# Routing each group of tokens inside the latent-value stage, with expert rows scattered to one region per expert

### What does this kernel compute?

```python
h = _rmsnorm(x, rms_weight)                 # x is the layer-normalised stream
ht = h.reshape(-1, d)                       # 4096 x 512
logits = ht @ router_w                      # 8 experts
probs = jax.nn.softmax(logits, axis=-1)
topv, topi = jax.lax.top_k(probs, K)        # K = 2
topv = topv / jnp.sum(topv, axis=-1, keepdims=True)
w_dense = jnp.zeros((t, e), ht.dtype).at[jnp.arange(t)[:, None], topi].set(topv)
g = jnp.einsum('td,edf->tef', ht, w_gate)   # F = 256
u = jnp.einsum('td,edf->tef', ht, w_up)
eo = jnp.einsum('tef,efd->ted', jax.nn.silu(g) * u, w_down)
moe = jnp.einsum('te,ted->td', w_dense, eo)
sh = jax.nn.silu(ht @ sw_gate) * (ht @ sw_up) @ sw_down
return (moe + sh).reshape(b, s, d)
```

### What was edited?

Stage 3 now picks the two experts of each token group by group (on DVE), counts ranks by two small matmuls, and keeps running fill marks of eight regions, one per expert, each of 4224 rows in DRAM. Each row of h is widened by four words (token number, first choice, the two shares) and is scattered by POOL to the regions of its two experts: eight indirect DMAs for a group, in place of one plain store. Stage 3 also loads one quarter of one expert's gate and up weights for each tile of tokens, splits it on ACT and DVE, and stores both parts in DRAM (wx). The residual is now loaded tile by tile into two buffers, the router's two padded weight tiles share one. The expert stage scatters the last group, fills the unused rows after each region's end, makes small tables of tiles, loads the split weights expert by expert, and loads each tile's rows with a plain DMA from ACT's queue, whose row number is read from a register. Token number and share of a row come out of the row. The table has 71 tiles. An add waits for the adds of other experts but may run beside one of its own.

```diff
-NTE = T * TOPK // P + E
+NTE = T * TOPK // P + E - 1
+REGION = T + P
+HX = H + 4
+HX_TOKEN, HX_FIRST, HX_SECOND_SHARE, HX_LEAD = range(H, HX)
...
# latent_values, sync
-            def h_store(g):
-                sp.wait_ge(s["hn"], (g + 2) * TG)
-                sp.dma_start(group_of(h_v, g), h[:, :, :]).then_inc(s["h_out"], 16)
+            def expert_part(n):
...
+                sp.dma_start(wx_raw[:, :], src).then_inc(s["wx_in"], 16)
+            def expert_store(g, t, ahead):
+                sp.wait_ge(s["wx_lo"], g * TG + t + 1)
...
+                for part, dram in zip(wx, wx_dram):
...
+                    sp.dma_start(dst[:, t, :], part[:, :].bitcast(F32)).then_inc(s["wx_out"], 16)
+                if ahead:
+                    sp.wait_ge(s["wx_out"], (g * TG + t + 1) * 32)
+                    settle(sp, s["settled_sp"])
+                    expert_part(g * TG + t + 1)
...
# latent_values, gpsimd
+            def scatter(g):
+                pool.wait_ge(s["routed"], g + 2)
+                settle(pool, s["settled_pool"])
+                for t in range(TG):
+                    for k in range(TOPK):
+                        nc.gpsimd.indirect_dma_start(
+                            hx_dram, bass.IndirectOffsetOnAxis(ap=slot_i[:, k, t:t + 1], axis=0), h[:, t, :], None
+                        ).then_inc(s["scattered"], 16)
             copy(0)
             with pool.Fori(1, G) as g:
+                scatter(g - 1)
                 copy(g)
...
# latent_values, scalar
             def normalise(g):
-                act.wait_ge(s["h_out"], g * 16 + 16)
+                    act.wait_ge(s["scattered"], g * TG * TOPK * 16)
...
+            def leads(g):
+                act.wait_ge(s["lead_in"], g + 1)
+                nc.scalar.activation(h[:, :, HX_LEAD], lead[:, :], ACT.Tanh, scale=0.5).then_inc(s["lead_out"], 1)
+            def expert_high(g, t):
+                act.wait_ge(s["wx_in"], (g * TG + t + 1) * 16)
+                nc.scalar.activation(wx[0][:, :], wx_raw[:, :], ACT.Copy, scale=rms_w[:, t:t + 1]).then_inc(s["wx_hi"], 1)
...
# latent_values, vector
+            def pick(step, k, src, out):
+                step(nc.vector.tensor_reduce(top[:, k, :], src, AX.X, ALU.max))
+                step(nc.vector.tensor_tensor(same[:, :, :], src, spread(top[:, k, :]), ALU.is_equal))
+                step(nc.vector.tensor_tensor(same[:, :, :], same[:, :, :], orders, ALU.mult))
+                step(nc.vector.tensor_reduce(out, same[:, :, :], AX.X, ALU.max))
+                step(nc.vector.tensor_tensor(hot[:, k], orders, spread(out), ALU.is_equal))
+            def slots(g):
+                step = route_chain(g, 11)
+                dve.wait_ge(s["rank_mm"], g + 1)
...
+                for t in range(TG):
+                    step(nc.vector.tensor_tensor(filled[:, t + 1, :], filled[:, t, :], total[:, t, :], ALU.add))
...
+                nc.vector.tensor_copy(slot_i[:, :, :], top[:, :, :]).then_inc(s["routed"], 1)
+            def expert_low(g, t):
+                dve.wait_ge(s["wx_hi"], g * TG + t + 1)
+                nc.vector.scalar_tensor_tensor(wx[1][:, :], wx_raw[:, :], rms_w[:, t:t + 1], wx[0][:, :].bitcast(F32),
+                                               ALU.mult, ALU.subtract).then_inc(s["wx_lo"], 1)
...
# latent_values, tensor
+            def ranks(g):
...
+                nc.tensor.matmul(lgT_ps[:, 0:TG * E], before, taken, start=True, stop=True)
+                nc.tensor.matmul(lgT_ps[:, TG * E:2 * TG * E], ones[:, :], taken, start=True, stop=True).then_inc(s["rank_mm"], 1)
...
# experts, sync
+            def expert_loads(e):
+                for part, dram in zip(wgu, wx_dram):
+                    sp.dma_start(part[:, e * HC:(e + 1) * HC, :].bitcast(F32), dram[e]).then_inc(s[f"w_in{e}"], 16)
+                sp.dma_start(wd[:, e * FC:(e + 1) * FC, :], d["ex_Wd"][:, e * FC:(e + 1) * FC, :]).then_inc(s[f"w_in{e}"], 16)
+            expert_loads(0)
+            sp.dma_start(out_dram[T:T + P, :], d["empty"][:, 0:H]).then_inc(s["pad_rows"], 16)
+            sp.dma_start(hx_dram[E * REGION:E * REGION + P, :], d["empty"]).then_inc(s["pad_rows"], 16)
+            sp.wait_ge(s["ends"], 1)
             for e in range(E):
-                _, low = up_weights(e)
-                sp.dma_start(low.bitcast(F32), d["ex_Wgu"][:, e * HC:(e + 1) * HC, :]).then_inc(s[f"wgu_in{e}"], 16)
+                end = sp.value_load(ends_i[0:1, e:e + 1], min_val=e * REGION, max_val=e * REGION + T)
+                sp.dma_start(hx_dram[bass.ds(end, P), :], d["empty"]).then_inc(s["pad_rows"], 16)
+            for e in range(1, E):
+                expert_loads(e)
...
# experts, gpsimd: the scatter of the last group, then
+            def add(k, i):
...
+                    pool.wait_ge(s[f"summed{(i + 1) % 2}"], earlier)
                 settle(pool, s["settled"])
                 nc.gpsimd.indirect_dma_start(
-                    out_dram, bass.IndirectOffsetOnAxis(ap=to_row[r][:, i:i + 1], axis=0), y[:, i % 2, :], None,
-                    compute_op=ALU.add).then_inc(s["summed"], 16)
+                    out_dram, bass.IndirectOffsetOnAxis(ap=row_id[:, i:i + 1], axis=0), y[:, i % 2, :], None,
+                    compute_op=ALU.add).then_inc(s[f"summed{i % 2}"], 16)
...
# experts, scalar (its weight scaling and copies are gone)
+            def load(k, i):
...
+                row = act.value_load(at(row_of, n), min_val=0, max_val=E * REGION)
+                act.dma_start(hs[:, i, :], hx_dram[bass.ds(row, P), :]).then_inc(s[f"loaded{i}"], 16)
...
+            act.wait_ge(s["pad_rows"], PADS * 16)
+            act.wait_ge(s["scattered"], TG * TOPK * 16)
+            act.wait_ge(s["tables"], 1)
```

More of the change, by code:

```diff
@@ L78, in constants, with empty_rows @@
     c[:, C_FIRST:C_FIRST + E] = E - np.arange(E)[None, :]
-    c[:, C_PAD] = T + row + 1
-    return c
+    c[:, C_SLOT:C_SLOT + E] = REGION * np.arange(E)[None, :]
+    c[:, C_ADDS:C_ADDS + NTE] = 16 * ((np.arange(NTE)[None, :] + 1) // 2)
+    return c
+def empty_rows():
+    rows = np.zeros((P, HX), np.float32)
+    rows[:, HX_TOKEN] = np.arange(T, T + P, dtype=np.int32).view(np.float32)
+    return rows
 class Steps:
@@ L1392, in latent_values @@
     aT = [sb(f"lv_aT{i}", [P, FC, GW], F32R) for i in range(2)]
-    lgT = h[0:E, 0, :]
+    lgT = x2[0:E, TG - 1, :]
+    wx = [sb(f"lv_wx{i}", [P, 2 * F], F32R) for i in range(2)]
+    wx_raw = wx[1].bitcast(F32)
+    placed = sb("lv_placed", [P, TOPK, TG, E], F32)
+    lg, masked = placed[:, 0], placed[:, 1]
+    same = sb("lv_same", [P, TG, E], F32)
+    hot = sb("lv_hot", [P, TOPK, TG, E], F32)
+    chosen = sb("lv_chosen", [P, TG, E], F32)
+    top = sb("lv_top", [P, TOPK, TG], F32)
+    code = sb("lv_code", [P, TG], F32)
+    lead = sb("lv_lead", [P, TG], F32)
     st = sb("lv_st", [P, TG, 6], F32)
@@ L1950, in experts @@
     y = sb("ex_y", [P, 2, H], F32)
[L1951 to L1964, removed]
+    row_id = sb("ex_row_id", [P, UE], U32)
+    share = sb("ex_share", [P, UE], F32)
+    ends_i = sb("ex_ends_i", [P, E], I32)
+    per_i = sb("ex_per_i", [P, E], I32)
+    per = sb("ex_per", [P, E], F32)
+    sums = [sb(f"ex_sums{i}", [P, E], F32) for i in range(2)]
+    jump = sb("ex_jump", [P, E], F32)
+    passed = sb("ex_passed", [P, NTE, E], F32)
+    jumps = sb("ex_jumps", [P, NTE, E], F32)
     expert_f = sb("ex_expert_f", [P, NTE], F32)
     expert = sb("ex_expert", [P, NTE], I32)
[L1967 to L1970, removed]
+    code = sb("ex_code", [P, NTE], F32)
+    place = sb("ex_place", [P, NTE], F32)
+    row_of = sb("ex_row_of", [P, NTE], I32)
+    alike = sb("ex_alike", [P, NTE], F32)
+    whole = sb("ex_whole", [P, NTE], F32)
+    adds_before = sb("ex_adds_before", [P, NTE], I32)
     hT_ps = [pb(f"ex_hT_ps{i}", [P, H], F32) for i in range(2)]
@@ L1975, in experts, with exists, at, column @@
     y_ps = [pb(f"ex_y_ps{i}", [P, H], F32) for i in range(2)]
[L1976 to L1982, removed]
+    names = """const_in w_in0 w_in1 w_in2 w_in3 w_in4 w_in5 w_in6 w_in7 w_ready pad_rows route ends tables scattered
+        loaded0 loaded1 loaded2 loaded3 hT_mm hT_hi hT_lo share_step shared gu_mm silu gated aT_mm aT y_mm y_sb
+        summed0 summed1 settled""".split()
     s = {n: sem("ex_" + n) for n in names}
     every = slice(None)
+    PADS = E + 2
+    TURNS = -(-NTE // UE)
     def first(g):
         return isinstance(g, int) and g == 0
-    def up_weights(e):
-        return (w[:, e * HC:(e + 1) * HC, :] for w in wgu)
+    def exists(k, i):
+        return not isinstance(k, int) or k * UE + i < NTE
+    def at(table, n):
+        return table[0:1, n:n + 1] if isinstance(n, int) else table[0:1, bass.ds(n, 1)]
+    def column(table, n):
+        return table[:, n:n + 1] if isinstance(n, int) else table[:, bass.ds(n, 1)]
+    def turns(engine, tile):
+        def run(k):
+            for i in range(UE):
+                if exists(k, i):
+                    tile(k, i)
+        run(0)
```

(126 more changed lines are left out.)

375 lines of the change are left out of this document (176 added, 199 removed).

### What does the profiler show before the change?

How to read it: one execution, slowest core, us unless ns; L and a number is a source line. 1 busy time by engine, 2 the same in 40 slices (tenths; PEclk the granted TensorE clock), 3 DMA queues, 4 the chain that set the end, 5 groups by cost and what they waited for, 6 DMA issues and landing times. The chain is left out here.

```text
span 1970.1 us, 30192 instructions
## 1 busy us (share of the span) xinstructions
PE 1756.2 (89%) x9884; PEld 1330.6 (68%) x9885; DVE 1010.8 (51%) x1988; ACT 791.2 (40%) x1442; POOL 542.3 (28%) x464
## 2 busy tenths in 40 slices
PE   5999997699999999759999999999842799999995
PEld 4777775677777777528888888888632566666663
DVE  5777774557777776754344344334349422223221
ACT  4676773444554554342332233232125122323231
POOL 6334331023333333410000000000016244444443
PEclk9999999799999999969999999999975899999998
DMA  5233321323322232474344244234043255555553
GB/s 186 103 119 112 120 104 65 130 70 112 112 76 86 83 98 83 133 222 101 82 114 110 65 124 124 54 110 124 28 188 122 47 93 93 93 95 96 92 94 64
DMA packets 109882, 203.19 MB, mean 103 GB/s; under 512 B 11152, under 2 KB 30352, under 8 KB 107408
## 3 DMA queue, kind: packets, MB, share of 16 engines
q1 hardware_dynamic: 93712, 164.90, 27.3%
q0 software_dynamic: 16128, 37.76, 10.5%
HBM read 122.40 MB, written 63.44 MB: 94 GB/s over the span
## 5 line engine op out<-in xcount | busy, mean ns | idle before, releaser
L1684 DVE TENSOR_TENSOR lv_oT<-lv_pv,lv_oT 128x512 fp32r<-128x512 f32 x128 | 88.2, 691 | 265.8 <-ACT lv_oT L1574 265.1
L1574 ACT CAST lv_oT<-lv_pv 128x512 fp32r<-128x512 f32 x128 | 75.1, 588 | 344.6 <-PE lv_pv L1826 344.5
L114 PE MATMUL lv_out<-lv_wvo,lv_oT 128*128 128x512 f32 x512 | 202.4, 395 | 0.0
L115 PE MATMUL lv_out<-lv_wvo,lv_oT 128*128 128x512 f32 x512 | 201.9, 394 | 0.0
L116 PE MATMUL lv_out<-lv_wvo,lv_oT 128*128 128x512 f32 x512 | 201.8, 394 | 0.0
L1536 POOL COPY front<-lv_x 128x512 f32<-128x512 f32 x32 | 18.5, 614 | 552.2 <-DMA out<-front 474.8
L2040 POOL DMA_INDIRECT out<-ex_y,ex_to_row x72 | 114.4, 1588 | 191.6 <-DMA out<-ex_y,ex_to_row 123.9
L2255 DVE TENSOR_TENSOR ex_gated<-ex_gu_ps,ex_gated 128x256 f32<-128x256 f32 x72 | 30.6, 425 | 221.3 <-ACT ex_gated L2112 221.3
L2329 PE MATMUL ex_y_ps<-ex_wd,ex_aT 128*128 x288 | 136.1, 595 | 0.9 <-DVE ex_aT L2263 0.6
L114 PE MATMUL ex_gu_ps<-ex_wgu,ex_hT 128*128 x288 | 121.1, 420 | 10.8 <-issue 6.5
L116 PE MATMUL ex_gu_ps<-ex_wgu,ex_hT 128*128 x288 | 114.0, 396 | 0.0
(11 more groups left out here) (310 smaller groups left out, 4394.6 us busy)
## 6 DMA issues: line engine op xcount, KB each, us to landing
lv_probs<-probs SPq DMA_DIRECT2D x96, 256.0 KB, 3.9
ls_qr<-ls_turned SPq DMA_DIRECT2D x128, 128.0 KB, 2.4
probs<-ls_parts SPq DMA_DIRECT2D x64, 256.0 KB, 2.3
front<-in_xT SPq DMA_DIRECT2D x8, 1024.0 KB, 5.6
front<-in_x SPq DMA_DIRECT2D x8, 1024.0 KB, 6.4
xa_xres<-in_x SPq DMA_DIRECT2D x8, 1024.0 KB, 5.2
front<-x SPq DMA_DIRECT2D x8, 1024.0 KB, 6.0
lv_xres<-x SPq DMA_DIRECT2D x8, 1024.0 KB, 8.1
```

The lines of the kernel that those rows point to most:

```text
L114: nc.tensor.matmul(out, a[0], b[0], start=first, stop=False)
L115: nc.tensor.matmul(out, a[0], b[1], start=False, stop=False)
L1574: nc.scalar.copy(oT[0][:, t % 2, :, b * S:(b + 1) * S], pv_ps[b % 2][:, :].rearrange("p (h q) -> p h q", h=NH)).then_inc(s["o_hi"], 1)
L1684: nc.vector.tensor_tensor(oT[1][part], pv_ps[b % 2][:, :].rearrange("p (h q) -> p h q", h=NH), oT[0][part].bitcast(F32), ALU.subtract).the ...
```

### How fast was the old version?

| what | value |
|---|---|
| median of 3 runs | 1969.19 us (1969.08 to 1974.52) |
| profiled execution, its time / its span | 1972.03 us / 1970.1 us |
| busy share PE / DVE / ACT / POOL | 89% / 51% / 40% / 28% |
| mean DMA rate over the span | 103 GB/s |
| stage 3's last matmul ends | about 1454 us |
| first load of the expert stage is issued | 1458.22 us |

### What was predicted before the run?

Bounds: PE in stage 3 (busy 489 of 500 us), then a stretch without expert tiles, with weights loaded at 331 GB/s. Terms -67 - 6 - 6 + 8 = -71 us gave about 1898 us, range 1878 to 1924.

### Faster or slower?

Faster: a run takes 0.66% less time than it did.

The changed kernel takes 1959.71 us (median of five, 1956.3 to 1960.83) beside 1973.58 us for the kernel before in the same set of runs. The ratio is 0.9934, 95% interval 0.9923 to 0.9945: faster by 0.7%, where 3.6% was forecast.

A forecast was written before the change was run, and what follows sets the result against it.

The forecast's parts named there:

- The direction: Whole kernel: faster by over 0.3%, chance 0.96; within 0.3% 0.015, slower 0.025.
- the removed work: Between stage 3 and expert tiles: all-at-once routing, 128 placing matmuls and weight split go; 21 to 24 us replace 90, about -67.
- all have room beside PE: Stage 3: added DVE work, scatters and traffic fit beside PE; 5 us allowed for last group's exposed steps, 3 for stalls.
- The rival of the prediction: Stage 3: eight scatters in sequence on POOL, some 5 us each; PE loses over 10 us in seven groups; 1985 us; slower 0.025.
- The start: Expert stage before the first transposes: constants, short DVE chain, scatters, pad rows and one row load, 21 to 24 us.
- 8 us for expert 0's weights and the pad rows behind them: Expert stage's start: pad rows wait behind expert 0's 2.6 MB, 8 us at 331 GB/s.
- 12.8 us for the eight scatters: Expert stage's start: eight scatters at an estimated 1.6 us of issue each, as the add at the end has.
- PE's 5.56 us for a tile: Expert tiles: they pass every 5.56 us, and the PE pace of a tile stays.
- the tile less: Expert tiles: one tile is removed, 5.6 us, entered as -6 in the sum.
- the shorter end: Kernel's end: adds of one expert may overlap, so the queue of adds shortens by some 6 us.

### Why was the prediction wrong?

**The direction and the removed work were right.** The forecast was that routing and weight splitting between the stages would nearly vanish, for 67 us, and that the kernel would gain 71 us. It gained 14: ratio 0.9934 (0.9923 to 0.9945), 1973.58 to 1959.71 us. The stretch from the expert stage's first load to its first product shrank from 92.9 to 49.8 us. But stage 3, which took over the moved work, became 59.5 us longer where 8 had been allowed.

**The step that failed: "all have room beside PE".** The prediction took the busy shares of stage 3 (VectorE 211 of 500 us, DMA engines 40%) as room for the moved work and allowed 8 us, 3 of them for stalls. Stage 3 became 59.5 us longer. The room was there: with the same bytes loaded and stored but no split, stage 3 ended 39.0 us sooner than in the changed kernel, and with the split but no bytes 45.4 us sooner. With neither it was 40.7 us (the runs differ by up to 4 us before the first tile). What cost was that the two were tied together through queues that run in order. SyncE stores a weight quarter, waits for it to land, and asks for the next; the store stood behind a residual load that waits for VectorE. ScalarE reached the split up to 9.6 us before its quarter was there (97.9 us in all), and the attention's latents behind it made PE wait 4.4 to 5.6 us in six of the eight groups; after each of these six waits the granted clock stood at 0.50, 1.2 GHz, for the next 3 us. A group took 78.0 us on the mean (76.4 to 79.4) in place of 69.8. This is the main cause of the lost gain, and it is shown: moving three of each group's four stores and next loads ahead on the queue, with nothing else changed, made stage 3 25.0 us shorter (1937.66 us in all).

Three parts can be told apart, best from the first tile's residual add to the last tile's, which leaves out how the runs differ before it. That stretch took 523.4 us before and 580.5 us in the changed kernel, 57.1 of the 59.5 us. First, 23.5 us go with that order alone (557.0 us with the stores ahead). Second, another 21.3 us go with the weight work whatever the place of the store (535.7 us with no weight work at all). Since the bytes alone cost 5.5 us (541.2 us) and the split alone nothing (535.6 us), most of this part too comes only when both are there. With the stores ahead ScalarE's wait for the latents' load rose from 4.4 to 35.2 us, since the same queue then held back the tile loads while it waited for its store; when each group's first store was moved ahead too, ScalarE's wait for quarters fell from 48.6 to 17.8 us and PE gained nothing (1937.98 us). That the round trip through one queue is the whole of this second part was not shown: no run had all bytes, the split and two buffers. Third, 12.3 us stay without any weight work, 1 to 2 us on each group. They belong to routing, ranks, scatter and the residual load in pieces, which were not taken apart.

**The rival of the prediction was wrong in its mechanism.** It had the eight scatters of a group run one after another and delay the copy and the normalised rows by over 10 us. In the trace the eight are issued every 1.27 us and overlap (each lands in 5.9 us in the middle case), and with all scatters kept and no weight work the kernel took 1917.64 us. That was a delay in the right stage, from the wrong one of the two moved parts. The scatters may still add to it: at the group boundary looked at they were issued from 1081.9 to 1092.1 us, just when the weight store took 6.4 us in place of its usual 3.8 and the DMA share was 1.04. No run keeps the weight work and drops the scatters, so their share stays open.

**The start was mis-sized.** The forecast had 21 to 24 us to the first transposes; it took 33.5 (1517.8 to 1551.3). The chain of it, in a run that has the same start and only declares expert 0's weights ready before the other experts' loads are issued: pad rows issued by SyncE one by one until 1533, 10.26 us until the last has landed, 7.55 us for a row load that shares the DMA engines with the weights. The estimate had 8 us for expert 0's weights and the pad rows behind them and gave the row load no time of its own (3.1 us in the middle case over all tiles). Its 12.8 us for the eight scatters fell out of the chain: they were issued beside the pad rows, from 1518.4 to 1528.8 us. Then came 15.2 us of PE waiting for a sign that SyncE gives only after all weight loads are issued, which the prediction did not see in the code. Taking that wait away brought the first product 13.0 us forward but the end only 4.7 us, because the adds under the weight loads took up to 9.4 us.

```profile
1551.30 1.09 PE L2359 MATMUL ex_hT_ps<-ex_const,ex_hs 128*128 128x128 f32 x4 [38.71 <-DMA ex_hs<-hx]
1567.56 0.79 PE L126 MATMUL ex_gu_ps<-ex_wgu,ex_hT 128*128 x1 [15.17 <-SPq L2176]
```

These are PE's first transposes and its first product in the changed kernel's expert stage, with the idle time before each in brackets.

**The tiles gave more than forecast.** The prediction kept PE's 5.56 us for a tile and counted 12 us from the tile less and the shorter end. The stretch from the first product to the end shrank by 28.7 us. The tile less is some 5.5 us of it, and from PE's last matmul to the end it took 13.8 us in place of 20.2, the 6 us forecast; the other 17 us are a faster pace of the tiles. Busy time of 1700 to 1900 us, PE first, before and then after:

```profile
1700.00:1900.00 200.00, 195.35 (x811) 132.34 (x810) 57.02 (x111) 61.01 (x111) 96.01 (x90) 1.00 0.52 94
```

```profile
1700.00:1900.00 200.00, 200.00 (x844) 137.25 (x843) 73.12 (x234) 63.46 (x115) 59.66 (x39) 1.00 0.56 100
```

PE did not set the pace of that stage before: it stood idle 4.65 us in 200, and its matmuls number 811 against 844 now. Before, POOL gathered rows and added results in one order, each add behind the one before it, and ScalarE's output copy waited 57.4 us for adds. The adds were issued 5.56 us apart on the mean, (1959.96 - 1565.43) / 71, which is the pace of the tiles, while twelve tiles in a row (1778.4 to 1840.0 us) passed through PE at 5.13 us each. Now the loads come from another queue, two adds may overlap, and PE runs on at about 5.3 us a tile (376 us for 71 tiles). The forecast read the mean pace of the tiles as PE's own. That the chain of adds set it is read from these rows; no run changed the adds alone, and the row loads moved to another queue at the same time.

### What carries over to other kernels?

A low busy share says that work fits, not that it arrives in time. When work moves beside a busy engine, write down for each in-order queue what each new wait stands in front of, and how long its round trip is beside the time until the buffer is wanted again; here a store of 6.4 us and a load of 3.9 us stood against the 6.5 us from the end of one split (1081.8 us) to the moment when ScalarE was ready for the next (1088.3 us). Before taking an engine's pace as the bound of a loop, look whether it idles at all in that loop, and whether another chain has the same period: 2% of idle time stood over a serial chain of adds with the period of the tiles, 5.56 us.

### What did the runs show of the hardware?

Two results were not expected. A PE stall of 4.4 us left the granted clock at 0.50 for the next 3 us and at 0.70 for the following 4 (after the other five stalls of 4.5 to 5.6 us: 0.50, and then 0.64 to 0.83), an estimated 2.7 us of full clock (0.5 x 3 + 0.3 x 4) lost on top of the stall. And with the experts' weights in flight, at a DMA share of 0.98 to 1.01 and 371 to 383 GB/s, an indirect add of 128 rows took 7.7 to 9.4 us in place of 4.6, and a plain load of 258 KB took 7.55 us in place of 3.1.
